# Layer 1's products in a two-layer gated-einsum kernel: low parts all on GpSimd, one high part in four written by VectorE from PSUM, eight sigmoid slots

## The diff under test

Three things. POOL makes the low part of every unit. For one unit in four (u % 4 == 3, in place of u % 4 == 1) DVE makes the high part by multiplying the linear part in PSUM by the sigmoid straight into the f16 tile, ahead of the same product in f32; the copy and the low subtraction on DVE are gone. Layer 1's sigmoids get eight slots, all of `WK`, so a sigmoid waits for the low part of eight units earlier; the upper four are those of the einsum's output, so at a chunk's start ACT waits for the stores and statistics of the einsum before.

```diff
+        sig1 = WK[:, :].rearrange("p (s q k r) -> p s q k r", s=UB, q=2, r=PR)
...
-        SPLITS_V = (1,)
+        HIGHS_V = (3,)
+        HIGHS_A = 4 - len(HIGHS_V)
...
 # PE, ahead of the einsum
-                        pe.wait_ge(abhi_done, (q + 1) * (NP // 4 * SPLITS_P))
-                        pe.wait_ge(ablo_done, (q + 1) * (NP // 4 * SPLITS_P))
-                        pe.wait_ge(ablo_done_v, (q + 1) * (NP // 4 * len(SPLITS_V)))
+                        pe.wait_ge(abhi_done, (q + 1) * (NP // 4 * HIGHS_A))
+                        pe.wait_ge(abhi_done_v, (q + 1) * (NP // 4 * len(HIGHS_V)))
+                        pe.wait_ge(ablo_done, (q + 1) * NP)
...
 # ACT, gates
-                        before = masks_before if layer == 0 else split_before
-                        reached(act, *before(q * (NP // 4) + n8 * (UB // 4) - 1, u))
+                        if layer == 0:
+                            tile = sig[:, u % 4]
+                            reached(act, *masks_before(q * (NP // 4) + n8 * (UB // 4) - 1, u))
+                        else:
+                            tile = sig1[:, u]
+                            reached(act, ablo_done, n - (UB - 1))
+                            if u >= 4 and isinstance(n8, int):
+                                reached(act, k_stored[u - 4], q * (16 * CHUNK // 4))
+                                reached(act, acc_done, q * CHUNK + CH)
...
 # ACT, chunk
-                    if layer == 1:
-                        high(q, NP // UB - 1, UB - 1)
...
 # POOL, layer 1
-                with pool.Fori(0, NP // 4) as n4:
-                    for u in range(4):
-                        if u not in SPLITS_V:
-                            made = sum(v not in SPLITS_V for v in range(u + 1))
-                            pool.wait_ge(abhi_done, q * (NP // 4 * SPLITS_P) + (n4 * SPLITS_P + made))
-                            nc.gpsimd.tensor_tensor(ab_rows(ab_lo, n4, u), sig[:, u], ab_rows(ab_hi, n4, u),
-                                                    ALU.subtract).then_inc(ablo_done, 1)
+                with pool.Fori(0, NP // UB) as n8:
+                    for u in range(UB):
+                        made = u // 4 + 1 if u % 4 in HIGHS_V else u // 4 * HIGHS_A + u % 4 + 1
+                        fours = q * (NP // 4) + n8 * (UB // 4)
+                        if u % 4 in HIGHS_V:
+                            pool.wait_ge(abhi_done_v, fours + made)
+                            pool.wait_ge(prod_done[1], q * NP + (n8 * UB + u + 1))
+                        else:
+                            pool.wait_ge(abhi_done, fours * HIGHS_A + made)
+                        nc.gpsimd.tensor_tensor(ab_rows(ab_lo, n8, u), sig1[:, u], ab_rows(ab_hi, n8, u),
+                                                ALU.subtract).then_inc(ablo_done, 1)
...
 # DVE, products
+                            gate = sig1[:, u]
+                            if u % 4 in HIGHS_V:
+                                V.tensor_tensor(ab_rows(ab_hi, n8, u), lin, gate, ALU.mult).then_inc(abhi_done_v, 1)
                             V.tensor_tensor(gate, lin, gate, ALU.mult).then_inc(prod_done[1], 1)
-                            fours = q * (NP // 4) + (n8 * (UB // 4) + u // 4 + 1)
-                            if u % 4 - 1 in SPLITS_V:
-                                whole = sig[:, u % 4 - 1]
-                                dve.wait_ge(prod_done[1], n)
-                                V.scalar_tensor_tensor(ab_rows(ab_hi, n8 * (UB // 4), u - 1), whole, 1.0, whole,
-                                                       ALU.mult, ALU.max).then_inc(abhi_done_v, 1)
-                            if u % 4 - 2 in SPLITS_V:
-                                dve.wait_ge(abhi_done_v, fours)
-                                V.scalar_tensor_tensor(ab_rows(ab_lo, n8 * (UB // 4), u - 2), sig[:, u % 4 - 2], 1.0,
-                                                       ab_rows(ab_hi, n8 * (UB // 4), u - 2),
-                                                       ALU.mult, ALU.subtract).then_inc(ablo_done_v, 1)
```

More of the change, by code:

```diff
@@ L278, in build @@
         ablo_done = sem("ablo_done")
-        ablo_done_v = sem("ablo_done_v")
         p_in = [sem(f"p_in{s}") for s in range(2)]
@@ L329, in masks_before, with ab_rows @@
             return msk_done, fours * MASKS_P + sum(w not in MASKS_V for w in range(v + 1))
-        SPLITS_V = (1,)
[L332 to L344, removed]
+        HIGHS_V = (3,)
+        HIGHS_A = 4 - len(HIGHS_V)
+        def ab_rows(tile, n8, u):
+            return tile[:, :, :, ds(n8 * (UB * PR) + u * PR, PR)]
         def mask_tile(eng, n4, u):
@@ L870, in gates @@
                         act.wait_ge(proj_done[layer], n + 1)
-                        before = masks_before if layer == 0 else split_before
-                        reached(act, *before(q * (NP // 4) + n8 * (UB // 4) - 1, u))
-                        nc.scalar.activation(sig[:, u % 4], unit(layer, u)[:, :, 0:2 * CHUNK, :],
+                        if layer == 0:
[7 more added lines that the diff above has]
+                                reached(act, acc_done, q * CHUNK + CH)
+                        nc.scalar.activation(tile, unit(layer, u)[:, :, 0:2 * CHUNK, :],
                                              ACT.Sigmoid, scale=T[:, 22:23] if layer == 0 else T[:, 28:29]
@@ L880, in high @@
                 def high(q, n8, u):
-                    if u % 4 not in SPLITS_V:
+                    if u % 4 not in HIGHS_V:
                         act.wait_ge(prod_done[1], q * NP + (n8 * UB + u + 1))
-                        nc.scalar.activation(ab_hi[:, :, :, ds(n8 * (UB * PR) + u * PR, PR)], sig[:, u % 4],
-                                             ACT.Copy).then_inc(abhi_done, 1)
+                        nc.scalar.activation(ab_rows(ab_hi, n8, u), sig1[:, u % UB], ACT.Copy).then_inc(abhi_done, 1)
                 def chunk(q, last=False):
@@ L1312, in products @@
                         lin = unit(layer, u)[:, :, 2 * CHUNK:4 * CHUNK, :]
-                        gate = sig[:, u % 4]
                         if layer == 0:
+                            gate = sig[:, u % 4]
                             V.tensor_tensor(gate, lin, gate, ALU.mult).then_inc(prod_done[0], 1)
```

## The computation

```python
zn = _sparse_norm(z, alpha_in, beta_in)
a = sigmoid(_lin(zn, W_ga, b_ga)) * _lin(zn, W_la, b_la)
b = sigmoid(_lin(zn, W_gb, b_gb)) * _lin(zn, W_lb, b_lb)
k = jnp.einsum('bitc,bjtc->bijc', a, b)
kn = _sparse_norm(k, alpha_o, beta_o)
return sigmoid(_lin(zn, W_go, b_go)) * _lin(kn, W_lo, b_lo)
```

## The kernel as it stood

| what | value |
|---|---|
| median time | 1127.15 us |
| profiled execution: its time, its span | 1127.89 us, 1126.1 us |
| busy over the span: PE, DVE, ACT, POOL | 89%, 77%, 61%, 47% |
| layer 1, projections of the second chunk, 775.4 to 820.3 us, busy of 44.9 us: PE, DVE, ACT, POOL | 40.17, 37.86, 34.93, 30.59 us |
| the same of the fourth chunk, 912.4 to 957.4 us, of 45.0 us | 40.35, 37.88, 33.79, 30.58 us |
| layer 1: one sigmoid on ACT (x128), one high part on ACT (x96) | 678 ns, 630 ns |
| layer 1: ACT's sigmoids idle before start, for DVE's low part; for PE | 14.6 us; 19.2 us |
| layer 1: PE's wait ahead of its einsums for POOL's last low part, four times | 11.8 us |
| granted TensorE clock in the four projection stages | 1.00 |

### One profiled run, no edit

How to read it: one execution, slowest core, us unless ns; L and a number is a source line. 1 busy time by engine, 2 the same in 40 slices (tenths; PEclk the granted TensorE clock), 3 DMA queues, 4 the chain that set the end, 5 groups by cost and what they waited for, 6 DMA issues and landing times.

```text
span 1126.1 us, 36346 instructions
## 1 busy us (share of the span) xinstructions
PE 1005.5 (89%) x14204; PEld 784.8 (70%) x14204; DVE 868.8 (77%) x1302; ACT 688.3 (61%) x1102; POOL 526.2 (47%) x447
## 2 busy tenths in 40 slices
PE   5699798579999999978999994989989898879997
PEld 5543333268898888968999994768777786645554
DVE  6817988966876868678888887866848678479997
ACT  5757565455656556565776672766847667546664
POOL 0001554586190734606777771542716437045553
PEclk9989999779999999998999996989999999989999
DMA  9800000000302112079989920003040130499995
GB/s 350 305 10 0 0 1 0 1 2 19 135 4 113 41 65 89 22 217 263 209 193 200 202 49 1 4 29 126 4 135 20 52 102 3 150 186 281 267 273 188
DMA packets 173196, 121.32 MB, mean 108 GB/s; under 512 B 69764, under 2 KB 152068, under 8 KB 173064
## 3 DMA queue, kind: packets, MB, share of 16 engines
q1 hardware_dynamic: 173064, 119.34, 39.8%
HBM read 68.99 MB, written 50.33 MB: 106 GB/s over the span
## 4 chain that ended last, share of the span: by engine, by line
PE 58%; DVE 16%; issue 11%; ACT 4%; DMA 4%; POOL 3%; DVEq 1%; SPq 1%; ACTq 0%; POOLq 0%
PE PS L494 53%; DVE WK L1399 4%; DMA AB<-x 3%; PE PS L760 3%; ACT WK L874 2%; PE PS L792 2%; DVE AB L1329 1%; DVE AB L1258 1%; DVE WK L1320 1%; POOL XT_ALL L997 1%; DVE AB L1325 1%; POOL AB L1058 1%; POOL AB L349 1%; DVE XT_ALL L1279 1%; DMA AB<-k_scratch 1%
## 5 line engine op out<-in xcount | busy, mean ns | idle before, releaser
L494 PE MATMUL PS<-EFF,XT_ALL 64*128 64x64 f16 (+1 forms) x10368 | 343.6, 201 | 8.7 <-POOL XT_ALL L997 3.6
L494 PEld LDWEIGHTS PS<-EFF,XT_ALL 64*128 64x128 f16 (+1 forms) x10368 | 316.4, 97 | 42.4 <-issue 16.4
L494 PE MATMUL PS<-AB 128*128 128x256 f16 (+3 forms) x1482 | 298.6, 355 | 41.8 <-POOL AB L1058 11.8
L494 PEld LDWEIGHTS PS<-AB 128*128 128x128 f16 (+3 forms) x1482 | 204.7, 140 | 133.6 <-issue 38.1
L874 ACT ACTIVATE WK<-PS,T 128x512 f32<-128x512 f32 x256 | 171.1, 683 | 94.9 <-PE PS L494 69.1
L1058 POOL TENSOR_TENSOR AB<-WK,AB 128x512 f32 x96 | 122.3, 1276 | 152.7 <-ACT AB L884 151.2
L349 POOL TENSOR_TENSOR AB<-WK,MS 128x512 f32 x96 | 130.6, 1388 | 105.6 <-DVE WK L1315 105.5
L997 POOL TENSOR_TENSOR XT_ALL<-AB,XT_ALL 128x512 f32 (+1 forms) x59 | 69.8, 1191 | 165.2 <-DVE XT_ALL L1279 154.9
L1068 POOL TENSOR_TENSOR WK<-XT_ALL 128x512 f32 (+1 forms) x64 | 73.8, 1155 | 85.3 <-PE PS L745 58.4
L1315 DVE TENSOR_TENSOR WK<-PS,WK 128x512 f32<-128x512 f32 x128 | 86.8, 689 | 31.2 <-ACT WK L874 24.9
L1320 DVE TENSOR_TENSOR WK<-PS,WK 128x512 f32<-128x512 f32 x128 | 87.3, 685 | 22.4 <-ACT WK L874 22.4
(11 more groups left out here) (194 smaller groups left out, 1593.8 us busy)
## 6 DMA issues: line engine op xcount, KB each, us to landing
AB<-x SPq DMA_DIRECT2D x64, 512.0 KB, 7.0
p_scratch<-WK SPq DMA_DIRECT2D x32, 512.0 KB, 2.6
k_scratch<-WK SPq DMA_DIRECT2D x64, 256.0 KB, 2.1
AB<-k_scratch SPq DMA_DIRECT2D x32, 512.0 KB, 11.4
out<-AB SPq DMA_DIRECT2D x16, 1024.0 KB, 11.4
AB<-p_scratch SPq DMA_DIRECT2D x29, 512.0 KB, 7.6
AB<-p_scratch SPq DMA_DIRECT2D x2, 640.0 KB, 6.4
RAW<-w SPq DMA_DIRECT2D x2, 256.0 KB, 2.6
```

The lines of the kernel that those rows point to most:

```text
L494: return nc.tensor.matmul(dst, lhsT, rhs, start=start, stop=stop)
```

## On the chip

Run time went down by 1.8%.

| | before | after |
|---|---|---|
| median time | 1127.81 us (4 runs, 1126.86 to 1130.52) | 1107.94 us (4 runs, 1107.85 to 1108.94) |
| ratio of after to before, 95% interval | | 0.9822, 0.9803 to 0.9841 |
| span of the profiled execution | 1126.1 us | 1105.8 us |
| PE's idle time ahead of the four einsums, sum | 11.8 us | 6.3 us |
| the four einsums, sum | 95.3 us | 87.7 us |

What follows compares the result with a forecast made beforehand. TensorE, GpSimd and ScalarE near 9.3 to 9.9 us per eight units in layer 1's projections; expected period 10.2 us from 10.65, 16 times, 7.2 us gained with the tail about unchanged: 1120 us, range 1114 to 1127.

Steps and rivals of the forecast that it cites:

- TensorE nearly the limit, held by VectorE's products: Layer 1's projections: TensorE needs about 9.94 us of the 10.65 us per eight units; the rest waits for VectorE's product.
- The pace, 7.2 us forecast: Layer 1's projections: the period for eight units falls from 10.65 to 10.2 us, 16 times, 7.2 us gained.
- the 0.3 us set aside for that: Layer 1's projections: a period near 10.2 us, above TensorE's need of about 9.94, as three nearly full engines disturb each other.
- the 0.71 us: Layer 1's projections, 722.67 to 733.32 us: TensorE's wait for VectorE's product in eight units.
- 11.4 us at most: Layer 1's projections: the gain if TensorE ran at its own need, 0.71 us per eight units, 16 times.
- The tail ahead of each einsum "about as now": Ahead of each einsum: about unchanged; the last low part comes after fewer handovers, but GpSimd may lag by part of a unit.
- The eight slots: given no cost: Layer 1's sigmoids: those sharing slots with the einsum's output should find their stores landed.
- The feared slow end, GpSimd at its mean of 1.276 us: Layer 1: eight units take 10.2 + 0.5 us, plus 1.2 us more for each of four einsums, 1132 us.

## Review

### Why the prediction was wrong

The forecast was 1120 us (1114 to 1127); the kernel took 1107.94 us. The direction was right, but of a gain of 19.9 us it had 7.2.

**The main cause.** In layer 1's projections VectorE no longer has instructions that read and write SBUF alone. Before, its copy (0.70 us) and its subtraction (1.51 us) for one unit in four held up the products behind them and stretched GpSimd's subtractions. Dividing the work in the new way alone, with four slots, took 1108.7 us; the eight slots alone 1128.0 us, no change from 1128.2. Moving the low parts is not enough: with all low parts on GpSimd but VectorE's copy kept the kernel took 1132.5 us (1127.0 before, run beside it), and with the copy made a second product from PSUM, four slots still, 1108.4 us. What the second product gives while the low part stays on VectorE was not tried. The gain then has three terms: pace 6.8 us, a shorter wait ahead of the einsums 5.5 us, and TensorE's clock, which no longer falls in that wait, 7.6 us.

**TensorE nearly the limit, held by VectorE's products: right.** The forecast took its own need as 9.94 us per eight units from the 10.65 us period; it is 9.89 us now, without a wait.

**The pace, 7.2 us forecast and 6.8 measured: near in sum by luck, as two errors cancel.** The period came out at 9.88 us and not at 10.2: TensorE, GpSimd and ScalarE, all over 80% busy, did not disturb each other, so the 0.3 us set aside for that was too much. But the saving was multiplied by 16 groups of eight units, as if each had the full stall. The wait for products at TensorE's weight loads, where the 0.71 us was read, was 8.2 us in all before and is 1.3 now, 6.9 us less and not 16 x 0.71. So the "11.4 us at most" was too much for this term, and it was no bound for the change.

**The tail ahead of each einsum "about as now": the first step that failed.** TensorE's idle time there was 2.85 to 2.99 us and is 1.45 to 1.67 us now, 5.5 us less in all. Ahead of the first einsum it lost 1.40 us. GpSimd's last subtraction took 1.59 us beside VectorE's and takes 1.17 now, 0.4 us less. It began 1.3 us behind TensorE's last projection and begins 0.2 us behind it now, 1.1 us less, as the products and high parts ahead of it no longer come late; 0.15 us went back in the handover to TensorE. The forecast had seen that stretched subtractions are in the mean of 1.276 us and did not ask where they stand: one stood ahead of every einsum. Which engine makes the last high part is of little weight: with the new division, but that part on ScalarE, the four waits were 5.8 us in all against 6.3.

**The clock: the step that was missing, 7.6 us, the largest term.** The forecast treated the einsums as fixed. Before, after some 3 us without a matmul, TensorE's granted clock fell to 0.50 (1.2 GHz), 0.8 us ahead of the start of the first einsum and 0.6 to 1.1 us behind the start of the other three, and the four took 95.3 us; now it stays 1.00 (2.4 GHz) through idle times of 1.45 to 1.67 us and they take 87.7 us. Two runs show that the idle time is the cause. With GpSimd given two more subtractions ahead of each einsum in the kernel after, which put the idle time back to 3.1 to 3.2 us, the einsums took 7.2 us more, the clock read 0.50 again and the kernel took 1121.6 us (1107.9 without them). With 22 unused matmuls in the gap of the kernel before, all einsums took 21.94 us and the kernel 1121.3 us in place of 1128.2. The Trainium skill, "TensorE: Matmul & The Clock Gate", Part 1, says that the array's clock is set by how busy TensorE has been recently, and names two states, 1.2 and 2.4 GHz. The traces agree: TensorE did 24 matmuls in the first 5 us of the first einsum at 0.50 and 45 at 1.00.

**The eight slots: given no cost, rightly, and also no gain.** The profile's 14.6 us of ACT's wait for the low part, which the forecast named beside VectorE's load, was a symptom. With eight slots and the old division of the work it vanished and came back as a wait of ScalarE's high parts for products, 36.6 us in place of 14.7.

**The feared slow end, GpSimd at its mean of 1.276 us: did not come.** Its mean is 1.162 us over 128 subtractions. GpSimd can bind this kernel by another mechanism: with all low parts on it and VectorE's copy kept, four units took 5.27 us, as GpSimd waited 0.75 us for the stretched copy while its own subtractions stayed at 1.16 us. That this kernel took 1132.5 us, next to the feared 1132, is chance. The Trainium skill, "SBUF — State Buffer", section "SBUF: two separate sides", says that a GpSimd instruction that reads SBUF and a VectorE instruction with two SBUF inputs take turns at a shared pair of ports, the later one blocked for the whole of the other. The trace agrees: the copy, which reads the product twice, started 0.88 us ahead of the end of GpSimd's subtraction, ended 0.55 us behind it and took 1.43 us; in the kernel before it started 0.13 us ahead of such an end, ended 0.56 us behind it and took 0.69 us. A product with one input in PSUM took 0.69 us beside GpSimd's subtractions. VectorE's own subtraction looks the same: ahead of the first einsum it started at 747.99 us under GpSimd's and ended at 749.51 us, some 0.55 us behind GpSimd's end near 748.95, so by this reading some 0.9 us of its 1.52 us were a wait; GpSimd's next subtraction, begun meanwhile, took 1.59 us. The change took this wait away too.

### What to carry to other kernels

Ahead of a move of work to GpSimd, list what VectorE still does with both inputs in SBUF: moving the subtraction alone cost 5.5 us, and with VectorE fed from PSUM the same move gained 20. When a change shortens a wait ahead of a dense stretch of matmuls, read the granted clock in the first microseconds of that stretch: here it was worth more than the wait itself (7.6 against 5.5 us). A wait that vanishes from the table by one more buffer has often only moved; look at what the producer does in front of the late instruction.

### What was not expected of the hardware

Idle times of 2.85 to 3.2 us ahead of the einsum brought the granted clock to 0.50 in all twelve einsums of the kernel before, the one with the wait put back and the one with eight slots alone; idle times of 1.36 to 1.67 us did so in none of the twelve of the kernel after, of the new division with four slots and of the second product with four slots. The fall does not have to come while TensorE idles: in three of the four einsums of the kernel before it came 0.6 to 1.1 us behind their start.

The price differs from einsum to einsum with like idle times: 1.6 us with 2.99 us of idling and 2.8 us with 2.98 us in the same execution. It goes with how long the clock stood at 0.50 inside the einsum. In the first einsum that was from its start to 756.6 us, 6.0 us; half of that, 3.0 us, is an estimate of what TensorE lost, and it measured 2.8. In the second it was from 821.5 to 824.9 us, 3.4 us; half is 1.7, and it measured 1.6. A longer wait did not cost more: with the low parts moved and the copy kept, TensorE idled 4.40 to 4.56 us ahead of each einsum, and each took 1.4 to 2.7 us more than 21.92. Why the clock stood at 0.50 longer in some einsums is open.
